# Graph layer and top-2 experts on one core: zeroing the scattered rows in layer 1, the expert tables inside layer 2's branch, and other queues for the late expert weights

**Trace summary.** One profiled execution on the slowest core, in us unless ns is written; L12 is line 12 of the kernel. 1 busy time (PEld: TensorE's weight loads), 2 busy tenths in 40 slices (PEclk: granted clock), 3 DMA queues, 4 the chain that ended last, 5 costly groups with the idle time before them and its releaser, 6 DMA issues.

```text
span 2299.8 us, 64140 instructions
## 1 busy us (share of the span) xinstructions
PE 2056.9 (89%) x21169; PEld 1806.2 (79%) x21170; DVE 1484.1 (65%) x4237; ACT 1110.3 (48%) x2012; POOL 583.3 (25%) x473
## 2 busy tenths in 40 slices
PE   0069999989898999999999999999299999999996
PEld 0058888777777888888888888888189999999996
DVE  5977676676777677344444444444377787778775
ACT  5456666567777555333333333333144444444443
POOL 4600000025555100022232223222123222222322
PEclk9999999999999999999999999999699999999998
DMA  8324444345656222264544455444653332333332
GB/s 186 115 58 171 154 175 148 129 164 205 211 201 221 114 112 113 78 227 148 162 165 154 150 168 159 154 151 147 120 184 48 48 48 48 49 47 50 46 50 33
DMA packets 135981, 293.86 MB, mean 128 GB/s; under 512 B 48272, under 2 KB 107792, under 8 KB 122624
## 3 DMA queue, kind: packets, MB, share of 16 engines
q1 hardware_dynamic: 90896, 209.13, 28.1%
q0 software_dynamic: 35808, 77.74, 14.1%
q10 hardware_dynamic: 9232, 6.44, 0.9%
HBM read 164.31 MB, written 128.96 MB: 128 GB/s over the span
## 4 chain that ended last, share of the span: by engine, by line
PE 75%; DVE 13%; issue 5%; DMA 3%; ACT 2%; SPq 1%; DVEq 0%; POOL 0%; ACTq 0%; POOLq 0%
PE bank L1008 36%; PE bank L1219 12%; PE bank L1235 12%; PE bank L1035 6%; DVE onehots L1430 5%; PE bank L999 5%; PE bank L1021 1%; PE bank L1018 1%; DMA arena<-split_d 1%; PE bank L1206 1%; DVE work L1317 1%; DVE sel L1592 1%; DMA xs_d<-work 1%; DMA arena<-in_x 1%; DVE i L1588 1%
## 5 line engine op out<-in xcount | busy, mean ns | idle before, releaser
L1008 PE MATMUL bank<-arena 128*128 128x256 f16 x9604 | 1214.7, 273 | 0.0
L1008 PEld LDWEIGHTS bank<-arena 128*128 128x128 f16 x9604 | 886.6, 98 | 90.0
L858 ACT ACTIVATE arena<-bank 128x392 f16<-128x392 f32 x784 | 378.2, 497 | 271.2 <-PE bank L999 258.5
L967 ACT ACTIVATE work<-bank,eb1T,cc 128x256 f32<-128x256 f32 x448 | 252.8, 564 | 330.3 <-PE bank L1219 329.4
L1219 PE MATMUL bank<-work,arena 128*128 128x256 f16 x2688 | 367.9, 274 | 1.1 <-DVE work L1695 1.1
L1235 PE MATMUL bank<-arena,work 128*128 x2688 | 366.2, 273 | 0.0
L999 PE MATMUL bank<-onehots 128*128 128x98 f16 x3136 | 272.4, 209 | 57.9 <-DVE onehots L1430 24.1
L999 PEld LDWEIGHTS bank<-onehots 128*128 128x128 f16 x3136 | 213.6, 99 | 107.9 <-DVE onehots L1430 48.7
L1235 PEld LDWEIGHTS bank<-arena,work 128*128 128x128 f16 x2688 | 262.9, 98 | 30.6 <-issue 0.2
L1219 PEld LDWEIGHTS bank<-work,arena 128*128 x2688 | 261.5, 98 | 31.4 <-issue 1.3
L757 POOL DMA_INDIRECT out_nodes<-work,ml x112 | 174.2, 1555 | 432.4 <-DVE work L1713 381.9
(11 more groups left out here) (197 smaller groups left out, 1896.6 us busy)
## 6 DMA issues: line engine op xcount, KB each, us to landing
adj_d<-arena SPq DMA_DIRECT2D x47, 1568.0 KB, 5.4
arena<-adj_d SPq DMA_DIRECT2D x47, 1568.0 KB, 6.5
arena<-in_L_ffn_W SPq DMA_DIRECT2D x32, 512.0 KB, 6.1
work<-in_L_ffn_W POOLq DMA_DIRECT2D x32, 512.0 KB, 5.8
split_d<-work POOLq DMA_DIRECT2D x32, 512.0 KB, 4.9
work<-xs_d SPq DMA_DIRECT2D x56, 256.0 KB, 2.7
arena<-split_d POOLq DMA_DIRECT2D x5, 2048.0 KB, 10.6
arena<-in_x SPq DMA_DIRECT2D x7, 896.0 KB, 5.5
```

Of the source, the lines that this page charges most:

```text
L858: act.activation(view.rearrange("p a (s n) -> p a s n", n=GRP), cps[j % 2][:, 0:SUB * KW].rearrange("p (s a n) -> p a s n", s=SUB, n=GRP), ...
L967: act.activation(gel[c % 2], hps[c % 4][:, 0:FT], ACT.Gelu, bias=eb1T[:, bass.ds(e, 1), c], scale=cc[:, 3:4]).then_inc(s_gel, 1)
L1008: last = pe.matmul(into[:, 0:D], adj[slot][:, a * P:(a + 1) * P], table[:, a, h * D:(h + 1) * D], start=(a == 0 and h == 0), stop=(a == NT ...
```

**Timings so far.**

| what | before |
|---|---|
| time, median of 3 | 2302.79 us |
| the profiled execution's own time | 2301.7 us |
| its span in the trace | 2299.8 us |
| busy TensorE matmul / VectorE / ScalarE / GpSimd | 89% / 65% / 48% / 25% |
| chain that ended last: TensorE / VectorE / issue / DMA | 75% / 13% / 5% / 3% |
| scatter of meta_d around the end of layer 2, issue to landing | 3.2 to 3.6 us, median 3.4 |
| adjacency block to DRAM (1568 KB), issue to landing, median of the page | 5.4 us |
| load of 256 rows of xs_d (256 KB), issue to landing, median | 2.7 us |
| load of one expert's weights (2048 KB), issue to landing, median | 10.6 us |
| adjacency blocks stored from 400 to 700 us | 17, so 17.6 us each |
| all DMA traffic | 293.86 MB |

**Reference program.**

```python
def sage(x, src, dst, W_l, b_l, W_r):
    summed = segment_sum(take(x, src), dst)
    mean_nb = summed / maximum(deg, 1.0)[:, None]
    return mean_nb @ W_l + b_l + x @ W_r

h = relu(sage(layernorm(x), ...layer 1...))
x = x + sage(h, ...layer 2...)
xf = layernorm(x)
top_w, top_i = top_k(xf @ Wg + bg, 2);  top_w = softmax(top_w)
for e in range(8):
    out = out + w_dense[:, e:e+1] * (gelu(xf @ W1[e] + b1[e]) @ W2[e] + b2[e])
x = x + out
```

**Patch.** The rows of `xs_d` are all zeroed in 42 DMAs of 1280 rows (1.31 MB each, a 1 KB row of zeros read again and again) on SyncE's queue, one behind each adjacency store of layer 1; GpSimd waits for all of them before the first scatter. All of `meta_d` is filled by one DMA ahead of layer 2. The filler writes behind layer 2 and what VectorE computed for them are gone. The sum over the placed rows and the tables stand inside the branch of layer 2 on TensorE and VectorE. The biases `eb2b` are loaded ahead of layer 2. ScalarE, in place of GpSimd, issues the weight loads of experts 3 and 4 in the last tile of layer 2, and those of experts 5 to 7 once the first two blocks of rows have landed.

```diff
@@ -63,6 +63,11 @@
 CAPR = NPAD + FT
 NF = (NPAD * 2 + NE * (FT - 1)) // FT
 assert NF % 2 == 0
+FILLS, FILL = 42, 10
+assert FILLS * FILL * P >= NE * CAPR + FT
+META_P = 104
+META_ROWS = META_P * 2 * FT
+assert META_ROWS >= NE * CAPR + FT
 QT = 7
 NX = NT // QT
 EARLY = 3
@@ -106,8 +111,8 @@
     deg_d = dram("deg_d", (NPAD,), F32)
     split_d = dram("split_d", (NE, P, WE), F16)
     table_d = dram("table_d", (NPAD, 2 * D), F16)
-    xs_d = dram("xs_d", (NE * CAPR + FT, 2 * D), F16)
-    meta_d = dram("meta_d", (NE * CAPR + FT, 2), I32)
+    xs_d = dram("xs_d", (FILLS * FILL * P, 2 * D), F16)
+    meta_d = dram("meta_d", (META_ROWS, 2), I32)
     with ExitStack() as ctx:
         def sb(name, shape, dt):
@@ -163,7 +168,8 @@
         eb2b = part(work, 9216, NE * D, F32).rearrange("p (e c) -> p e c", e=NE)
         etab = [part(work, 2048 + i * 2 * NE * NF, NE * NF, F32, 1).rearrange("p (e f) -> p e f", e=NE)
                 for i in range(2)]
-        zrow = part(work, 6144, 4 * D).rearrange("p (h c) -> p h c", h=2)
+        zrow = part(work, 4096, 4 * D).rearrange("p (h c) -> p h c", h=2)
+        mfill = part(work, 0, 4 * FT, I32, META_P).rearrange("p (k f c) -> p k f c", k=2, c=2)
         crow = part(work, 0, COARSE, I32, GP)
         crow16 = part(work, 2 * COARSE, COARSE, I16, GP)
@@ -490,26 +492,36 @@
             sp.wait_ge(s_flag, 1)
             bad = sp.value_load(flag[0:1, 0:1], min_val=0, max_val=1)
             with sp.If(bad < 1):
+                def fill(n):
+                    sp.dma_start(xs_d[bass.ds(n * FILL * P, FILL * P), :].rearrange("(p r) c -> p r c", r=FILL),
+                                 zrow[:, 0:1, :].to_broadcast([P, FILL, 2 * D])).then_inc(s_fill, 16)
+
                 def store_adj(u, slot):
                     sp.wait_ge(s_evac, BPT * u + BPT)
                     sp.dma_start(adj_d[bass.ds(u, 1), :, :].rearrange("a p n -> (a p) n"), adj[slot]
                                  ).then_inc(s_adj_out[slot], 16)
                 store_adj(0, 0)
                 store_adj(1, 1)
+                sp.wait_ge(s_zeros, 1)
                 with sp.Fori(1, NE) as i:
                     store_adj(2 * i, 0)
+                    fill(2 * (i - 1))
                     sp.wait_ge(s_wraw_used, 4 * i - 2)
                     load_pair(i - 1, 1)
                     store_adj(2 * i + 1, 1)
+                    fill(2 * (i - 1) + 1)
                     sp.wait_ge(s_wraw_used, 4 * i)
                     load_pair(i, 0)
                 store_adj(2 * NE, 0)
                 sp.wait_ge(s_wraw_used, 4 * NE - 2)
                 load_pair(NE - 1, 1)
                 store_adj(2 * NE + 1, 1)
+                assert 2 * (NE - 1) + 2 * (NT // 2 - 2 - NE) == FILLS
                 with sp.Fori(NE + 1, NT // 2 - 1) as i:
                     store_adj(2 * i, 0)
+                    fill(2 * (i - 2))
                     store_adj(2 * i + 1, 1)
+                    fill(2 * (i - 2) + 1)
                 store_adj(NT - 3, 0)
             with sp.Else():
                 with sp.Fori(1, NE) as i:
@@ -519,11 +531,14 @@
                     load_pair(i, 0)
                 sp.wait_ge(s_wraw_used, 4 * NE - 2)
                 load_pair(NE - 1, 1)
+                sp.wait_ge(s_zeros, 1)
+                with sp.Fori(0, FILLS) as n:
+                    sp.dma_start(xs_d[bass.ds(n * FILL * P, FILL * P), :].rearrange("(p r) c -> p r c", r=FILL),
+                                 zrow[:, 0:1, :].to_broadcast([P, FILL, 2 * D])).then_inc(s_fill, 16)
                 general(0)
             sp.wait_ge(s_zrow, 1)
-            sp.dma_start(xs_d[NE * CAPR:NE * CAPR + FT, :].rearrange("(h p) c -> p h c", p=P), zrow).then_inc(s_none, 16)
-            sp.dma_start(meta_d[NE * CAPR:NE * CAPR + FT, :].rearrange("(h p) c -> p h c", p=P), metap[:, :, :]
+            sp.dma_start(meta_d.rearrange("(p r) c -> p (r c)", p=META_P), mfill.rearrange("p k f c -> p (k f c)")
                          ).then_inc(s_none, 16)
             sp.dma_start(out[NPAD:NPAD + FT, :].rearrange("(h p) c -> p h c", p=P), zrow.bitcast(F32)
                          ).then_inc(s_none, 16)
@@ -532,6 +547,8 @@
                 sp.dma_start(wts[:, e, :], split_d[e]).then_inc(s_early, 16)
             for i in range(2):
                 sp.wait_ge(s_whl_out[i], 16 * NW // 2)
+            sp.dma_start(eb2b, eb2.rearrange("e c -> (e c)").rearrange("(a n) -> a n", a=1).to_broadcast(
+                [P, NE * D])).then_inc(s_eb2, 16)
             with sp.If(bad < 1):
                 def load_adj(t, slot):
@@ -561,35 +578,26 @@
                 general(1)
-            sp.wait_ge(s_t[1], NT)
-            sp.wait_ge(s_acc[1], NT)
-            sp.wait_ge(s_early, 16 * EARLY)
-            sp.nop().then_inc(s_exp, EARLY)
-            sp.dma_start(eb2b, eb2.rearrange("e c -> (e c)").rearrange("(a n) -> a n", a=1).to_broadcast(
-                [P, NE * D])).then_inc(s_eb2, 16)
-
             def load_rows(f, slot):
                 r = sp.value_load(tab[0:1, 1, bass.ds(f, 1)], min_val=0, max_val=NE * CAPR)
                 sp.dma_start(xl[slot], xs_d[bass.ds(r, FT), :].rearrange("(h p) c -> p h c", p=P)
                              ).then_inc(s_rows[slot], 16)
+
             def load_meta(f, slot):
                 sp.nop().then_inc(s_alone_sp, 1)
                 r = sp.value_load(tab[0:1, 1, bass.ds(f, 1)], min_val=0, max_val=NE * CAPR)
                 sp.dma_start(ml[slot][:, :, :], meta_d[bass.ds(r, FT), :].rearrange("(h p) c -> p h c", p=P)
                              ).then_inc(s_meta[slot], 16)
-            sp.wait_ge(s_pads, 1)
-            for i in range(NE):
-                r = sp.value_load(padi[0:1, i:i + 1], min_val=0, max_val=NE * CAPR - FT)
-                sp.dma_start(xs_d[bass.ds(r, FT), :].rearrange("(h p) c -> p h c", p=P), zrow).then_inc(s_pads_out, 16)
+            sp.wait_ge(s_t[1], NT)
+            sp.wait_ge(s_acc[1], NT)
+            sp.wait_ge(s_early, 16 * EARLY)
+            sp.nop().then_inc(s_exp, EARLY)
             for i in range(2):
                 sp.wait_ge(s_scat[i], 64 * even(NT)[i])
-            sp.wait_ge(s_none, 16 * 3)
-            sp.wait_ge(s_pads_out, 16 * NE)
             sp.wait_ge(s_tab, 1)
             load_rows(0, 0)
             load_rows(1, 1)
-            sp.wait_ge(s_padm_out, 16 * NE)
             load_meta(0, 0)
             load_meta(1, 1)
@@ -655,6 +661,7 @@
             pool.wait_ge(s_viol, 1)
             pool.partition_all_reduce(violr[:, :], viol[:, :], P, RADD).then_inc(s_violr, 1)
             low_x(NX - 1)
+            pool.memset(zrow, 0.0).then_inc(s_zeros, 1)
             pool.wait_ge(s_ssum, 2)
             pool.partition_all_reduce(ssall[:, 4:7], ssum[:, 4:7], P, RADD).then_inc(s_ssall, 1)
@@ -707,7 +714,11 @@
             pool.wait_ge(s_whl_out[0], 16 * NW // 2)
-            pool.memset(zrow, 0.0).then_inc(s_zrow, 1)
+            ch.link(pool.memset(mfill, 0))
+            pool.iota(mfill[:, :, :, 0], pattern=[[0, 2], [1, FT]], base=NPAD, channel_multiplier=0
+                      ).then_inc(s_zrow, 1)
+            pool.wait_ge(s_none, 16 * 2)
+            pool.wait_ge(s_fill, 16 * FILLS)
             with pool.If(bad < 1):
                 with pool.Fori(0, NT // 2) as i:
                     scatter(2 * i, 0)
@@ -727,26 +738,13 @@
                         pool.nop().then_inc(s_alone_pool, 1)
                 gathers(NT - 1, 1)
-            def load_late(e):
-                pool.dma_start(wts[:, e, :], split_d[e]).then_inc(s_late[(e - EARLY) % 2], 16)
-            pool.wait_ge(s_t[1], NT)
-            pool.wait_ge(s_acc[1], NT)
-            load_late(EARLY)
             scatter(NT - 1, 0)
-
             pool.wait_ge(s_exp, EARLY)
-            for i in range(2):
-                pool.wait_ge(s_rows[i], 16)
-                pool.wait_ge(s_meta[i], 16)
             for e in range(EARLY, NE):
-                if e < NE - 1:
-                    load_late(e + 1)
-                pool.wait_ge(s_late[(e - EARLY) % 2], 16 * ((e - EARLY) // 2 + 1))
+                pool.wait_ge(s_late[e - EARLY], 16)
                 pool.nop().then_inc(s_exp, 1)
-
             for i in range(2):
                 pool.wait_ge(s_x1_out[i], 16 * even(NT)[i])
-            pool.wait_ge(s_none, 16 * 3)
             def add(f, slot, before=None):
                 pool.wait_ge(s_y, 2 * f + 2)
@@ -933,6 +931,10 @@
                 act.dma_start(out[bass.ds((NT - 1 - p) * P, P), :], x1t[slot]).then_inc(s_x1_out[slot], 16)
                 act.wait_ge(s_x2t, p + 1)
                 act.activation(x2T, tpm[:, :].rearrange("p (b n) -> p b n", b=4), ACT.Copy).then_inc(s_x2tc, 1)
+                if last:
+                    act.wait_ge(s_acc[1], NT)
+                    for e in range(EARLY, EARLY + 2):
+                        act.dma_start(wts[:, e, :], split_d[e]).then_inc(s_late[e - EARLY], 16)
                 act.wait_ge(s_diff, p + 1)
```

(74 more changed lines are left out.)

**Estimate beforehand.** At the end of layer 2 the prediction took TensorE to stand still and the chain to be bound by waits, above all for the filler rows. The sum was 2302.8 - 18 + 1 = about 2286 us, range 2278 to 2296.

**Effect.** The kernel now needs 0.59% less time.

The changed kernel took 2286.88 us (median of 10, 2284.9 to 2294.67) against 2301.81 us for the kernel before beside it; the ratio is 0.9941, with a 95% interval of 0.9929 to 0.9952. The profiled execution took 2287.08 us with a span of 2285.6 us, 14.2 us less than the span before.

A forecast was written before the change was run, and what follows sets the result against it.

The forecast's parts named there:

- 18 us won: End of layer 2: without fillers on the path, the first expert matmul starts at about 1649 instead of 1666.84 us.
- The sum over the rows moves up by about 5 us when it stands inside the branch.: End of layer 2: the sum comes right behind the placing, so the tables come 5 us earlier, at about 1640.5.
- The first rows then wait for the scatter, which lands 3.4 us after its issue.: End of layer 2: last scatter done at about 1641, first rows issued at about 1641.5 instead of 1661.97 us.
- 2 us for ScalarE's three issues and for the DMA engines shared with 4 MB of weights, together.: Start of the experts: three loads ahead of ScalarE's first copy and DMA engines shared with weights cost 2 us.
- The fills fit into layer 1, 1 us lost.: Layer 1: 42 fills, 55 MB, one per block of about 17.6 us, adding 74 GB/s, cost 1 us in all.
- The rival, 24 us lost because the chunks of weights come late: Layer 1: fills delay weight chunks of 16 blocks, TensorE loses 1.5 us each; 2309 us; slower by over 0.3%: 0.06.
- The expert steps don't change.: Expert steps after layer 2: claimed to be unchanged, with no gain or loss entered in the sum.

**Why the prediction was right in its outcome, and which of its terms missed.**

**Main cause of the outcome.** The kernel became 14.9 us faster (2301.81 to 2286.88) because the writes of filler rows left the path between the last placing of layer 2 and the first expert step. Before, the last of eight such writes was 13.80 us on its way and the first rows were issued at 1661.97 us; after, at 1647.06. With only the zero fill changed and all else as before, the kernel took 2284.44 us against 2297.77 us, 13.3 us less. That is as much as the full change gave against an equally quick kernel before (2284.93 against 2297.65 us, 12.7 us less).

**The forecast of 2286 us, from 18 us won and 1 us lost.** The time fell in the range and 0.9 us from its centre. One term of the sum was too small, and part of the closeness is luck:

- *The sum over the rows moves up by about 5 us when it stands inside the branch.* It held. TensorE's idle time ahead of it fell from 6.2 to 1.5 us, and the tables were ready 4.1 us earlier although the last placing came 0.9 us later. With that part alone the kernel before took 2293.40 us against 2297.77 us, 4.4 us less. In the full change it stayed hidden, as the rows were issued 5.8 us after the tables, behind the scatter. The Trainium skill, "Runtime: NRT & Kernel Launch", section "Instruction fetch mechanics", says that a taken branch whose target is not in the window of fetched instructions forces a fetch before execution can go on. The trace agrees so far as the gap stands exactly where the branch ends, and is off the path when the work is put ahead of that end; that it is a fetch is not shown.
- *The first rows then wait for the scatter, which lands 3.4 us after its issue.* The right wait was named, and its price without the weights was nearly right: 3.0 to 4.3 us for the last scatter in the four profiles with the zero fill and without ScalarE's early loads. In the changed kernel it took 7.7 us (6.9 in a second profile), and the rows were issued at 1647.06 us, not at 1641.5. 0.9 us of the 5.6 is that the last placing itself came later in that execution.
- *2 us for ScalarE's three issues and for the DMA engines shared with 4 MB of weights, together.* This is the term that missed; it measured 5.3 us. The issues alone took 1.35 us, and TensorE waited 2.8 us for the copy behind them where it waited 1.1 us with no issues in the way: 1.7 us. The shared engines were 3.6 us: with the two early weight loads moved behind the first rows the last scatter took 4.1 us instead of 7.7. While they ran, from 1634 to 1638 us, they had 97.8% of the DMA engines and the scatter's queue moved nothing. The Trainium skill, "DMA: Bandwidth & Descriptors", section "Queues, rings and completion order", says that each DMA engine goes round between the queues that have work, a whole packet at a time. From 1638 to 1641 us the trace agrees so far as both queues move packets, 42 beside 71; from 1634 to 1638 us nothing of the scatter moved, so the rule alone does not give the delay. How the loads hold the scatter back stays open.
- *The fills fit into layer 1, 1 us lost.* It held: DMA share 0.56 to 0.79 in the stretch from 500 to 600 us, TensorE busy 90.51 of 100 us in both, 0.2 us lost at the last load of layer 2. Each fill had a block of about 17.6 us for its 9.4 us, and no engine waited for it. The rival, 24 us lost because the chunks of weights come late, needed them to land later than their slack; they landed at 5.4 us in place of 5.2.
- *The expert steps don't change.* They took 1.1 us less, which made up for part of the missed term. Before, GpSimd's first scatter-add stood behind five weight loads issued one behind another and started 27.4 us after the first expert matmul, and TensorE lost 1 us between 1700 and 1720 us to rows that came late. The chain of the kernel before has it:

```profile
1683.01 10.21 DMA arena<-split_d
...
1694.26 1.72 POOL out_nodes L757
...
1702.39 3.41 DMA work<-xs_d
```

  In the changed kernel the scatter-add started 22.9 us after the first expert matmul, and that wait is gone. But the wait was on the edge: with GpSimd's loads kept and other parts changed, the scatter-add came 26.3 to 27.1 us after the first expert matmul in three kernels, and TensorE lost nothing either.

From the start of the last placing to the first expert weight load the changed kernel took 20.2 us instead of 34.2, 14.0 us less where 18 were forecast. The placing started 0.9 us later, near the 1 us allowed for layer 1 (though the fills account for 0.2 of it at most), and the expert steps took 1.1 us less: 14.2 us between the two profiled executions. The forecast gain was 17 us, and the medians differ by 14.9. That the time itself came within 0.9 us of the forecast is luck to that extent: the expert steps gave 1.1 us that were not forecast, and the kernel before was also 1 us faster in this comparison (2301.81 us) than in the one the forecast started from (2302.79 us).

**What the third part of the change is worth.** It costs time. With the late weight loads back on GpSimd and the two other parts kept, the kernel took 2280.54 us against 2284.93 us for the full change on the same chip: 4.4 us. In the two profiles 4.1 us of it lie between the last placing and the first expert weight load (14.9 against 19.0 us), where the last scatter took 4.3 us instead of 6.9 and no issues stood ahead of ScalarE's first copy. With zero fill and tables together the gain is 17.1 us, near the sum of the parts by themselves, 13.3 and 4.4 us. Two attempts to keep the loads on ScalarE but later gave no gain over the full change. With all five behind the landing of the first rows the scatter was quick, but five issues stood ahead of ScalarE's first copy and TensorE waited 3.9 us for it (2285.36 against 2297.77 us before). With all five behind that copy the first matmul came 13.8 us after the last placing, and then 3.0 us were lost because the first scatter-add waited for all five weights (2285.43 us). Of the first of these two one thing looks odd: from last placing to first expert weight load it took 17.8 us, 1.2 to 2.4 us less than two profiles of the full change, yet it gained 12.4 us against the kernel before beside the full change's 12.7. In its profile the last placing started at 1633.72 us, against 1633.55 and 1632.44, and from the first expert weight load to the end it spent 632.9 us, against 631.8 and 632.3; that takes back 1.2 to 1.9 us. Why both are longer is open, and as it was timed on another chip than the full change, a microsecond either way is not settled.

**What to carry to other kernels.**

Writes whose place is known only late could be replaced here by writing everything early, in a stage that TensorE bounds: 53 MB more of traffic were free there, while 2 MB of fillers with their metadata were 13 us at the seam between two stages. At such a seam, look at what shares the DMA engines with the one small transfer that all wait for, and at what an engine must issue ahead of its first piece of work; a large prefetch that nobody needs for tens of microseconds should hold back neither. Moving it behind both was not enough here: of the four placements tried the best was the old one, with one load ahead of the scatter in its own queue and the others one behind another after the first rows, 17.1 us gained against 12.3 to 12.7 for the three on ScalarE's queue. When a prefetch is moved, follow who waits for it: here an unrelated scatter-add stood behind it in program order.

**What the runs showed of the hardware that was not expected.**

- Two loads of 2 MB on one queue made scatters of 128 rows on another queue take 6.6 to 7.7 us in two profiles. With a single load ahead of them in their own queue they took 2.8 to 4.3 us in three kernels, with none beside them 2.4 to 4.1 us in two, and beside the filler writes on two other queues 5.6 to 9.8 us in one.
- In the changed kernel the last packets of the scatter's queue had gone by about 1643 us, and SyncE, which waited for it, moved on at 1646.09. Between 1643 and 1646 us the trace has 3 packets of that queue, all under 512 bytes:

```profile
DMA packets 3, 0.00 MB, mean 0 GB/s; under 512 B 3, under 2 KB 3, under 8 KB 3
```

  So about 3 us of the 7.7 lie behind the data. In the second profile of that kernel the queue's last packet had gone by 1642 us and the scatter landed at 1644.1, 2 us later; with the weight loads behind the first rows it had gone by 1642 us too and the scatter landed at 1642.58, 0.6 us later. So much of what the loads cost lies there. What fills the time is not shown.
- The fills are small packets, 42 x 1280 of 1 KB each by the code (the count of packets rose from 135981 to 185635); one took 9.4 us (1.31 MB / 9.4 us is 139 GB/s), and 11.8 us between 500 and 700 us, beside the splitting of the weights. The adjacency stores ahead of them in the same queue landed in 5.4 us, as before.
